# First stage of a graph and expert network: one group per loop, search in PSUM, a ring of four groups of x, and the sum with x on TensorE

## What was changed

The loops hold one group. x lies in four buffers of a group and is loaded two groups ahead, one transfer per group instead of four. Each tile of a group has its own PSUM bank, and the first round of the search reads the product there instead of its copy in SBUF; the copy is still made. TensorE adds x to the first 256 columns by a product with the identity in float32, and the result is stored from the copy of h, one transfer per group; GpSimd's sum and its buffer are gone. Kept rows have one buffer of a group instead of two and are stored two tiles at a time. VectorE computes a group's scale and offset after the first round of the first pair instead of after all of its four.

```diff
-        x = sb("a_x", [SUB, 2, PER, D])
+        XRING = 4
+        x = sb("a_x", [SUB, XRING, PER, D])
-        left = sb("a_left", [SUB, 2, PER, D])
-        kept = sb("a_kept", [SUB, 2, PER, D])
-        xs = sb("a_xs", [SUB, PER, D])
+        left = sb("a_left", [SUB, PER, D])
+        kept = sb("a_kept", [SUB, PER, D])
-        hp = [pb(f"a_hp{i}", [128, 512]) for i in range(2)]
+        hp = [pb(f"a_hp{j}", [128, 512]) for j in range(PER)]
...
+        def groups_of(engine, m, body, first=1, last=G):
+            start, end = max(first, 1 + m * E0), min(last, 1 + (m + 1) * E0)
+            with engine.Fori(start, end) as g:
+                body(g)
...
+                def load_x(g):
+                    apart(sp, x_in, (g - 1) * 16, S["started"])
+                    apart(sp, hp_done, (g - (XRING - 1)) * PER, S["started"])
+                    sp.dma_start(half(x, g), rows_of(A["x"], g)).then_inc(x_in, 16)
...
+                def group(g, m, more=True):
+                    if more:
+                        load_x(g + 2)
                     load_raw(g, m)
-                    for j in range(PER):
-                        store_xs(g * PER + (j - PER), j)
-                    if more:
-                        load_x(g + 1, 1 - n)
+                    store_xs(g - 1)
+                    if not isinstance(g, int) or g > 1:
+                        store_kept(g - 2, 1)
                     zero_sums(g)
                     zero_slots(g)
-                    for j in range(PER):
-                        store_kept(1 - n, g * PER + (j - PER), j)
+                    store_kept(g - 1, 0)
...
                         pe.wait_ge(h_done, g * PER + j + 1)
-                        for k in range(KD):
-                            last = nc.tensor.matmul(hp[j % 2][0:SUB, :], xT[:, j, k, :], w[:, k, :], start=k == 0, stop=k == KD - 1)
-                        last.then_inc(hp_done, 1)
+                        pe.wait_ge(left_done, g * OF_GROUP + (j // 2 * 2 * ROUNDS + j % 2 + 1))
+                        nc.tensor.matmul(hp[j][0:SUB, :], xT[:, j, 0, :], w[:, 0, :], start=True, stop=False)
+                        nc.tensor.matmul(hp[j][0:SUB, 0:D], T["ident"][0:SUB, 0:SUB], slot_of(x, g, j), start=False, stop=False)
+                        nc.tensor.matmul(hp[j][0:SUB, :], xT[:, j, 1, :], w[:, 1, :], start=False, stop=True).then_inc(hp_done, 1)
...
-                def add_self(g, n, j):
-                    pool.wait_ge(h_done, g * PER + j + 3)
-                    pool.wait_ge(xs_out[j], g * 16)
-                    nc.gpsimd.tensor_tensor(xs[:, j, :], x[:, n, j, :], h[:, n, j, 0:D], ALU.add).then_inc(x_free, 1)
...
+                def largest(g, pair, r):
+                    for i in range(2):
+                        j = 2 * pair + i
+                        if r == 0:
+                            apart(dve, h_done, g * PER + (j + 1 + PER), S["started"])
+                        else:
+                            apart(dve, left_done, replaced(g, j, r - 1), S["started"])
+                        nc.vector.max(top[:, j, :], left[:, j, :] if r else hp[j][0:SUB, D:2 * D]).then_inc(top_done, 1)
...
+                def group(g, more=True):
+                    largest(g - 1, 0, 0)
+                    norm(g)
+                    for r in range(1, ROUNDS):
+                        largest(g - 1, 0, r)
+                    for r in range(ROUNDS):
+                        largest(g - 1, 1, r)
+                    if more:
+                        statistics(g + 1)
```

More of the change, by code:

```diff
@@ L234, in first_linear @@
         tp = [pb(f"a_tp{i}", [128, 512]) for i in range(2)]
-        hp = [pb(f"a_hp{i}", [128, 512]) for i in range(2)]
-        x_in = [[sem(f"a_x_in{n}_{j}") for j in range(PER)] for n in range(2)]
+        hp = [pb(f"a_hp{j}", [128, 512]) for j in range(PER)]
+        x_first = [sem(f"a_x_first{j}") for j in range(PER)]
+        x_in = sem("a_x_in")
         consts_in = sem("a_consts_in")
         edges_in = sem("a_edges_in")
-        x_free = sem("a_x_free")
         stats_done = sem("a_stats_done")
@@ L254, in first_linear @@
         kept_done = sem("a_kept_done")
-        kept_out = [[sem(f"a_kept_out{n}_{j}") for j in range(PER)] for n in range(2)]
-        xs_out = [sem(f"a_xs_out{j}") for j in range(PER)]
+        kept_out = [sem(f"a_kept_out{n}") for n in range(PER // 2)]
+        xs_out = sem("a_xs_out")
         raw_in = sem("a_raw_in")
@@ L264, in first_linear @@
         zeroed = sem("a_zeroed")
-        x_t = A["x"].rearrange("(t p) d -> t p d", p=SUB)
-        kept_t = M["kept"].rearrange("(t p) d -> t p d", p=SUB)
-        xs_t = M["xs"].rearrange("(t p) d -> t p d", p=SUB)
         names = ("W1", "W2", "Wo")
@@ L273, in first_linear @@
         PLANNED = 8
+        OF_GROUP = PER * ROUNDS
         zero_chunks = E1 * P.slots // ZERO
@@ L284, in expert_of, with rows_of, replaced @@
             return nc.s_assert_within(g - (1 + m * E0), 0, E0 - 1, skip_runtime_bounds_check_because="the group is one of this matrix")
[L286 to L309, removed]
+        def rows_of(dram, g, first=0, count=PER):
+            at = g * GRP + first * SUB
+            return dram[slice(at, at + count * SUB) if isinstance(g, int) else bass.ds(at, count * SUB), :].rearrange("(j p) d -> p j d", p=SUB)
+        def replaced(g, j, r):
+            return g * OF_GROUP + (OF_GROUP + j // 2 * 2 * ROUNDS + 2 * r + j % 2 + 1)
+        def groups_of(engine, m, body, first=1, last=G):
+            start, end = max(first, 1 + m * E0), min(last, 1 + (m + 1) * E0)
+            with engine.Fori(start, end) as g:
+                body(g)
         with nc.Block() as block:
@@ L345, in load_raw, with store_xs, store_kept @@
                     sp.dma_start(raw[:, :, :], A[f"L0_ffn_{names[m]}"][bass.ds(expert_of(g, m), 1), :, :].rearrange("e (k p) n -> p (e k) n", p=128)).then_inc(raw_in, 16)
-                def load_x(g, n):
-                    for j in range(PER):
[L350 to L354, removed]
+                def store_xs(g):
+                    apart(sp, h_done, g * PER + 2 * PER, S["started"])
+                    apart(sp, xs_out, g * 16, S["started"])
+                    sp.dma_start(rows_of(M["xs"], g), half(h, g)[:, :, 0:D]).then_inc(xs_out, 16)
+                def store_kept(g, n):
+                    apart(sp, kept_out[n], g * 16, S["started"])
+                    apart(sp, kept_done, g * PER + (2 * n + 2), S["started"])
+                    sp.dma_start(rows_of(M["kept"], g, 2 * n, 2), kept[:, 2 * n:2 * n + 2, :]).then_inc(kept_out[n], 16)
+                def group(g, m, more=True):
+                    if more:
+                        load_x(g + 2)
                     load_raw(g, m)
-                    for j in range(PER):
-                        store_xs(g * PER + (j - PER), j)
-                    if more:
-                        load_x(g + 1, 1 - n)
+                    store_xs(g - 1)
+                    if not isinstance(g, int) or g > 1:
+                        store_kept(g - 2, 1)
                     zero_sums(g)
                     zero_slots(g)
-                    for j in range(PER):
-                        store_kept(1 - n, g * PER + (j - PER), j)
+                    store_kept(g - 1, 0)
                 sp.sem_inc(rest_done, 1)
-                for m in range(len(names)):
-                    each_group(sp, m, lambda g, n: group(g, n, m, True), lambda g, n: group(g, n, m, False))
+                group(1, 0)
+                groups_of(sp, 0, lambda g: group(g, 0), 2)
+                groups_of(sp, 1, lambda g: group(g, 1))
+                groups_of(sp, 2, lambda g: group(g, 2), last=G - 2)
+                group(G - 2, 2, False)
+                group(G - 1, 2, False)
                 zero_sums(0)
@@ L375, in _ @@
                     sp.dma_start(rows, zeros[:, 0:rows.shape[1]]).then_inc(zeroed, 16)
[L376 to L383, removed]
+                store_xs(G - 1)
+                store_kept(G - 2, 1)
+                store_kept(G - 1, 0)
+                store_kept(G - 1, 1)
+                sp.wait_ge(xs_out, 16 * G)
+                for n in range(PER // 2):
+                    sp.wait_ge(kept_out[n], 16 * G)
                 sp.wait_ge(zeroed, 16 * (G + zero_chunks + 2))
@@ L389, in _, with transposed, take_h, group @@
                 act.sem_inc(xT_done, 2)
-                act.sem_inc(h_done, 2)
+                act.sem_inc(h_done, PER)
                 act.wait_ge(eps_set, 1)
-                def deviation(g, n):
-                    act.wait_ge(mv_done, g * PER + PER)
[L395 to L400, removed]
+                def transposed(g, j):
+                    act.wait_ge(tp_done, g * PER + (j + 1 + PER))
+                    nc.scalar.activation(xT[:, j, :, :], tp[j % 2][:, 0:KD * SUB].rearrange("p (k n) -> p k n", k=KD), ACT.Copy).then_inc(xT_done, 1)
+                def take_h(g, j):
+                    act.wait_ge(hp_done, g * PER + (j + 1))
```

(123 more changed lines are left out.)

23 lines of the change are left out of this document (8 added, 15 removed).

## The computation

```python
# N = 12500 rows of D = 256, float32; 212500 edges sorted by dst
def _maxk(x, k):                                  # k = 32
    _, idx = jax.lax.top_k(x, k)
    rows = jnp.arange(x.shape[0])[:, None]
    mask = jnp.zeros_like(x).at[rows, idx].set(1.0)
    return x * mask

def _L0_gnn_ref(feat, W_self, W_neigh, src, dst):
    h_self = feat @ W_self
    h_neigh = feat @ W_neigh
    h_sparse = _maxk(h_neigh, 32)                 # stage 1 writes these as kept rows
    summed = jax.ops.segment_sum(h_sparse[src], dst, num_segments=n)
    ...
    return h_self + summed / jnp.maximum(deg, 1.0)[:, None]

x = x + _L0_gnn_ref(_layernorm(x, axis=-1), W_self, W_neigh, src, dst)   # stage 1 writes x + h_self
x = x + _L0_ffn_ref(_layernorm(x)[None], ...)[0]  # three matrices of 8 experts, split in stage 1
x = x + _L1_gnn_ref(_layernorm(x), edge_weight, ...)
x = x + _L1_ffn_ref(_layernorm(x)[None], ...)[0]
```

## Where the time went without the edit

| what | value |
|---|---|
| time, median of 3 (lowest, highest) | 6988.94 us (6987.24, 6993.39) |
| profiled execution: time, span | 6987.14 us, 6985.6 us |
| granted TensorE clock, mean over the span | 0.842 |
| kept values of the first stage: 100 tiles, first and last start | 40.2 us, 555.8 us |
| last issue of a store of kept rows | 570.6 us |
| first VectorE instruction of the second stage | 581.9 us |
| per window of 200 us from 0, 200 and 400: TensorE clock | 0.74, 0.71, 0.68 |
| the same windows: GB/s | 134, 122, 139 |

### Profiler output for the unedited kernel

One profiled execution on the slowest core, in us unless ns is written; L12 is line 12 of the kernel. 1 busy time (PEld: TensorE's weight loads), 2 busy tenths in 40 slices (PEclk: granted clock), 3 DMA queues, 4 the chain that ended last, 5 costly groups with the idle time before them and its releaser, 6 DMA issues. The chain is left out here.

```text
span 6985.6 us, 109847 instructions
## 1 busy us (share of the span) xinstructions
PE 5159.7 (74%) x24068; PEld 4059.7 (58%) x24069; DVE 3391.4 (49%) x9183; ACT 2051.0 (29%) x3664; POOL 4323.4 (62%) x4452
## 2 busy tenths in 40 slices
PE   5454799999898999989989555555555555446998
PEld 2122677777777777777777344444444444335998
DVE  6572455545455555455545233333233233686675
ACT  2220343444443444434445000000000000344665
POOL 4445666566665665656651677777777777564554
PEclk7776899999999999999999777777777777556999
DMA  4334344344343443433431444444444444563221
GB/s 135 124 133 118 93 103 108 98 101 109 99 106 98 101 109 100 106 101 100 108 98 50 130 137 136 137 137 137 137 139 137 133 139 137 155 168 109 78 65 40
DMA packets 456766, 794.08 MB, mean 114 GB/s; under 512 B 85501, under 2 KB 322495, under 8 KB 456556
## 3 DMA queue, kind: packets, MB, share of 16 engines
q0 software_dynamic: 212096, 505.03, 28.3%
q1 hardware_dynamic: 231835, 274.37, 12.4%
q10 hardware_dynamic: 12625, 12.80, 0.6%
HBM read 594.17 MB, written 199.97 MB: 114 GB/s over the span
## 5 line engine op out<-in xcount | busy, mean ns | idle before, releaser
L667 POOL DMA_INDIRECT b_rows<-kept_rows,b_index x1664 | 1729.0, 1039 | 1173.6 <-PE b_sum_ps L737 721.3
L1469 POOL DMA_INDIRECT c_rows<-rel_rows,c_index x1664 | 1579.1, 949 | 661.5 <-issue 488.9
L1494 PE MATMUL c_sum_ps<-c_rows,c_sel 128*128 128x256 f32 x3328 | 1195.7, 523 | 883.3 <-DMA c_rows<-rel_rows,c_index 710.2
L1494 PEld LDWEIGHTS c_sum_ps<-c_rows,c_sel 128*128 128x128 f32 x3328 | 832.0, 262 | 1241.2 <-issue 661.6
L737 PE MATMUL b_sum_ps<-b_rows,b_sel 128*128 128x257 f32 x3328 | 928.7, 426 | 285.9 <-DVE b_sel L784 147.1
L737 PEld LDWEIGHTS b_sum_ps<-b_rows,b_sel 128*128 128x128 f32 x3328 | 665.6, 209 | 515.7 <-DMA b_rows<-kept_rows,b_index 208.6
L1163 ACT ACTIVATE b_h_part<-b_h_ps,b_shift,b_g 128x500 fp32r<-128x500 f32 x800 | 613.9, 767 | 1099.9 <-PE b_h_ps L991 1099.9
L1307 DVE TENSOR_TENSOR b_h_part<-b_h_full,b_h_part 128x500 fp32r<-128x500 f32 x800 | 530.8, 678 | 421.3 <-ACT b_h_full L1163 416.4
L1535 DVE TENSOR_TENSOR c_win<-c_sum_ps,c_so_far 128x256 f32<-128x256 f32 x208 | 88.2, 424 | 1301.6 <-PE c_sum_ps L1494 1295.1
L1023 PE MATMUL b_y_ps<-first_of_Wo,b_h_part 128*128 128x256 f32 x3200 | 644.5, 294 | 21.4 <-DVE b_h_part L1307 17.8
L1299 DVE SCALAR_TENSOR_TENSOR b_acc<-b_y_ps,b_gate,b_acc 125x256 f32 (+1 forms) x800 | 349.4, 479 | 608.2 <-PE b_y_ps L1023 606.9
(11 more groups left out here) (247 smaller groups left out, 8070.2 us busy)
## 6 DMA issues: line engine op xcount, KB each, us to landing
sum<-b_win POOLq DMA_DIRECT2D x208, 128.5 KB
b_rows<-kept_rows,b_index POOLq DMA_INDIRECT x1664, 2.9
c_rows<-rel_rows,c_index POOLq DMA_INDIRECT x1664, 2.8
c_so_far<-sum SPq DMA_DIRECT2D x208, 128.0 KB, 2.3
sum<-c_win SPq DMA_DIRECT2D x208, 128.0 KB
expert_rows<-a_zeros SPq DMA_DIRECT2D x32, 520.0 KB
f_w<-in_L_ffn_w POOLq DMA_DIRECT2D x16, 1024.0 KB, 8.3
f_rows<-expert_rows SPq DMA_DIRECT2D x49, 260.0 KB
```

The lines of the kernel that those rows point to most:

```text
L667: nc.gpsimd.indirect_dma_start(out=rows[:, j, 0:D], out_offset=None, in_=table, in_offset=bass.IndirectOffsetOnAxis(ap=index[:, parity, j: ...
L1469: nc.gpsimd.indirect_dma_start(out=rows[:, r, j, :], out_offset=None, in_=M["rel"], in_offset=bass.IndirectOffsetOnAxis(ap=index[:, r, j:j ...
L1494: nc.tensor.matmul(sum_ps[:, r % 2, 0:D], sel[:, r % 2, j, :], rows[:, r, j, :], start=j == 0, stop=j == CH - 1).then_inc(rows_used, 1)
```

## Timing with the edit

The kernel needs nearly the same time, 0.39% more.

| | before | after |
|---|---|---|
| time, median (lowest to highest), us | 6991.9 (6987.24 to 6997.41, 6 runs) | 7019.11 (7008.27 to 7029.06, 6 runs) |
| ratio, 95% interval | | 1.0039 [1.0026, 1.0052] |
| profiled execution: span, TensorE clock | 6985.6 us, 0.842 | 7024.5 us, 0.845 |
| first stage, up to VectorE's first instruction of the second | 581.9 | 554.4 |
| second stage, up to the first gather issue of the third | 3277.3 | 3333.1 |

The lengths are differences of first starts in the two traces. The first stage gave 27.5 us. The second stage, whose code is unchanged, took 55.8 us more, and the routing 9.3 us more: with the 1.1 us of the other two, 38.7 us of the span's 38.9.

A forecast was written before the change was run, and what follows sets the result against it. With x's wait gone, the ScalarE-TensorE chain was to bound first-stage groups: 15.1 us plus 1.3, about 16.5 against 20.8, so 24 x 4.3 = 103 us saved, less little at the ends: 6886 us, range 6840 to 6935.

The forecast's parts named there:

- 94% on faster: Whole kernel: chance 0.94 of faster by over 0.2%, 0.03 of within 0.2%, 0.03 of slower.
- the chain of ScalarE and TensorE: First stage, ScalarE to TensorE to ScalarE within a group: next limit, 15.1 us, with 1.3 us more about 16.5 per group.
- the saving of 103 us: First stage: about 16.5 us per group against 20.8, 24 x 4.3 = 103 us saved, less little at the ends.
- the wait for x: First stage, VectorE: 96.6 us in 400, 5.4 us per group, should go with x loaded two groups ahead.
- the issue stalls at the search: First stage, VectorE: 33.6 us on issue in 400; a loop of half the length may take some away.
- everything between the chain and the next rows: First stage: deviation, reciprocal and the raw weight's copy add about 1.3 us before the next group's rows.
- The sum with x on TensorE: First stage: product moved from GpSimd adds 0.95 or 0.45 us per tile, 2.3 us over four tiles, the first slow.
- the slower case that was feared: First stage: TensorE at its lower clock for good, 23.8 us per group, 72 us more, 7061 us; slower had chance 0.03.

## Looking back

### Why the prediction was wrong

The prediction was 6886 us, with 94% on faster; the measured time was 7019.11 us.

**The main cause of the slower time is where VectorE's later code lies.** The new first stage needs fewer instructions on VectorE, so all that follows, unchanged, begins 354 instructions earlier in its stream. The second stage then took 3333.1 us instead of 3277.3 and the routing 417.3 instead of 408.0: 65 us lost, against 27.5 us that the first stage gained. With nothing done to the changed kernel but unexecuted instructions that put VectorE's later code back, it took 6963.18 us, ratio to the kernel before 0.9951 [0.9934, 0.9967], the second stage 3280.4 us and the routing 408.2. The kernel before, with nothing changed but the place of its later code, took 7040.47 us, ratio 1.0069. The same padding on TensorE alone gave 1.0031, and on GpSimd or ScalarE alone (one run each) a group of the second stage took 127.3 and 127.2 us, as long as after the change (127.48; 125.29 before). The prediction took every later stage as unchanged because its source is, and said nothing of it. That is the step that turned the sign.

**The step that made the next limit the chain of ScalarE and TensorE, with 16.5 us per group of the first stage, failed, and with it the saving of 103 us.** The steps before it came true: the wait for x, 96.6 us in 400, is gone, and the issue stalls at the search fell from 33.6 to 1.2 us. The chain was sized well too: 15.67 us from the normalized rows to the last copy of h, predicted 15.1. But the median group stayed at 20.76 us (20.71 before), because the next group's rows stand on ScalarE behind the copy of an expert's raw weight, and that waits for its load: 5.97 us in the group that was read, 103.9 us in 400. This wait was in the trace before, 133.8 us in 400, more than the wait for x; it was left out, and 1.3 us was put in for everything between the chain and the next rows. It ought to have been asked whether the new order of loads shortens it. It did not shorten the load: behind 500 KB of x in the same queue the 256 KB take 11.9 us to land, 3.7 before. With the weight's copy moved to the end of the group, the first seven groups took 16.7 us in the mean: near the 16.5 that the prediction took for the chain.

**Behind the raw weight is the queue itself, as far as the runs show.** With the raw weight loaded ahead of x, the median group took 19.01 us and the stage ended 26 us earlier, at 528.5 us, but the load still took 11.3 us and more, and GpSimd began to wait for the store of kept rows. With the weight's copy at the end of the group, the groups after the first seven went up again, to 21.1 to 22.9 us between 290 and 466 us, and GpSimd waited 204.7 us in 400 for that store. One queue carries 500 + 256 + 500 + 502 + 520 + 500 = 2778 KB per group. At 135 GB/s of the whole core over 100 to 500 us that is 21.1 us (with KB of 1024 bytes), at the 147 GB/s of the run with the weight first 19.4 us, close to the groups measured. By itself this says only that every group moves these bytes. That the queue seldom stood empty says more: of the 400 windows of 1 us between 100 and 500 us, the DMA engines were busy for less than 5% in 12 before the change, in 3 after it and in none with the copy at the end; in 298 after the change they were busy for 25 to 45% and moved 112 GB/s in the mean. What holds the rate there was not isolated.

One rival was not separated from it. The waits form a loop: the store of kept rows stands ahead of the next loads in SyncE's order and waits for GpSimd, whose kept values stand behind the weight's difference, which waits for the load. SyncE's wait in it, over 100 to 500 us after the change:

```profile
SPq L88 <- POOL a_kept L472: 86.9, 19, 11.2
```

How much of a group is this loop and how much the queue's rate, no run tells.

**The sum with x on TensorE was counted as 2.3 us of a group and cost next to nothing.** Its product was put at 0.95 and 0.45 us per tile at the two clock levels; in one group it took 1.06 and 0.60. But with all but 8 of its columns taken away (one run) the median group took 20.70 us instead of 20.76, and ScalarE waited longer for the weight, since the chain was not the limit. TensorE's granted clock was 0.74 over 100 to 500 us (0.72 before), so the slower case that was feared, TensorE at its lower level for good, did not come; the slower result came from a place that the prediction had no case for.

**The range was too narrow** for the same reason: 95 us wide, it held only the uncertainty of one stage. Kernels with the same code in the first stage ended it between 536.9 and 564.0 us, and the place of VectorE's later code is worth 42 to 56 us of the second stage and 7 to 14 us of the routing beside that, over the traces of the eight kernels that have it at the slow place.

What stays open: how the place of VectorE's instructions delays a group. VectorE is busy half of the time, and the instruction transfers are as many, six per group; they fall on other instants of the group. TensorE's products wait 7 us longer for gathered rows over 22 groups, of 48 us lost. That the instants of the transfers make the delay isn't shown. Nor is it shown why the end of the first stage varies by 27 us among kernels whose padding comes only after it; each was profiled once, so that the place of code and the spread from run to run can't be told apart there.

### What to carry to other kernels

When the wait at the head of a group is taken away, look for the other waits on the same queue that stand in the group already, and count what that queue must move per group. When a change alters the number of instructions, compare the unchanged stages first: if they moved, put the later code back by instructions that are never executed, one engine at a time, before the change itself is judged. Here the change read as a loss of 0.39%; with the later code of all engines put back it was a gain of 0.28%, and with VectorE's alone 0.49%.

### What the runs showed of the hardware

- The place of one engine's code changed the time of loops whose instructions are the same. A group of the second stage took 125.11 to 125.29 us in the three kernels with VectorE's later code at the one place, and 126.94 to 127.48 in the eight others. The routing took 408.0 to 408.9 us at the one and 415.3 to 421.7 at the other.
- In every trace one queue of instructions makes six transfers of 8192 bytes in nearly every group of the second stage from its third on, for a loop whose code is the same each time. The Trainium skill, "Runtime: NRT & Kernel Launch", section "Instruction fetch mechanics", describes this: most engines keep only two blocks of instructions, and "A taken branch whose target isn't in the current 2-page window forces a DMA fetch of the target page before execution can continue". The trace agrees that code is fetched again in each group. The page has blocks of 16 KiB; the transfers of this queue (q14) are of 8192 bytes, and only those of the other one (q8) are of 16384. That one made 19 transfers before the change and 21 with 488 instructions added to TensorE alone, and none between 1000 and 3700 us. Which of the fetches, if any, held an engine up, no run here shows. Both queues over the whole program, before:

```profile
q14 instruction: 191, 1.56, 0.1%
q8 instruction: 19, 0.31, 0.0%
```

- The loop of one group fetched less code: the first stage saw 33 transfers of instructions from the span's start to 550 us before and 10 after, and VectorE's issue stalls at the search fell from 33.6 to 1.2 us in 400. Over 100 to 500 us, before and then after:

```profile
q14 instruction: 25, 0.20, 0.1%
```

```profile
q14 instruction: 5, 0.04, 0.0%
```

- An issue on a queue with much ahead of it takes long itself: the raw weight's took 0.42 us in the median before, and 5.26 us right behind 500 KB of x.
